# Adding expert results onto x2 in DRAM with an accumulating scatter, and keeping the down weights in SBUF

## What was changed

The scatter of a tile becomes an indirect DMA that adds onto DRAM. Its target is sum_d, where the attention part now stores x2, with two spare tiles behind it for empty rows. As two tiles of different experts can hold the same token, a send waits for the send before it where the expert changes, and for the one three back elsewhere (`landed`). The token field becomes one number in place of eight per slot. All down weights are loaded and split once ahead of the tiles, and each tile copies its expert's part: the high part on ScalarE as before, the low part on VectorE, where GpSimd subtracted it before. The last part loads sum_d and h1 only, keeps five steps in flight in place of four, and moves the small operations around the root from GpSimd to VectorE.

```diff
-            def low_down(t, older):
...
-                nc.gpsimd.tensor_tensor(wd_l[t.quad][:], wd[t.quad][:, 0:WD], wd_h[t.quad][:].bitcast(F32), ALU.subtract
-                                        ).then_inc(s["wl_ready"], 1)
+            def send(t):
+                pool.wait_ge(s["picked"], t.n + 1)
+                pool.wait_ge(s["gated"], t.n + 1)
+                if not isinstance(t.n, int):
+                    settled = pool.value_load(landed_i[0:1, ds(t.n, 1)], min_val=64, max_val=32 * NT)
+                    pool.wait_ge(o_out[1 - t.par], settled)
+                elif t.n > 0:
+                    pool.wait_ge(o_out[1 - t.par], 64 * ((t.n + 1) // 2))
+                at_least(pool, s["pads"], t.n)
+                nc.gpsimd.tensor_tensor(send_pad[:], send_one[:], send_one[:], ALU.mult).then_inc(s["pads"], 1)
                 for a in range(4):
-                    pool.indirect_dma_start(o_d, bass.IndirectOffsetOnAxis(ap=dest[t.quad][:, a:a + 1], axis=0),
-                                            o_g[t.par][:, a, :], None).then_inc(o_out[t.par], 16)
+                    pool.indirect_dma_start(sum_d, bass.IndirectOffsetOnAxis(ap=dest[t.quad][:, a:a + 1], axis=0),
+                                            o_g[t.par][:, a, :], None, compute_op=ALU.add).then_inc(o_out[t.par], 16)
...
+                nc.gpsimd.tensor_tensor(all_l[:, e:e + 4, :], wd[:, e:e + 4, 0:WD], all_h[:, e:e + 4, :].bitcast(F32),
+                                        ALU.subtract).then_inc(s["down_low"], 1)
...
             def low_x(t):
+                expert = dve.value_load(owner_i[0:1, ds(t.n, 1)], min_val=0, max_val=EXPERTS - 1)
...
+                nc.vector.tensor_copy(wd_l[t.quad][:, :].unsqueeze(1), all_l[:, ds(expert, 1), :])
...
             def pick(t):
-                tt(fields[:], xg[b][:, :, EW:ROW].rearrange("p a (c e) -> p a c e", c=2),
-                   hot[:, ds(t.n, 1), :].unsqueeze(1).broadcast_to([P, 4, 2, EXPERTS]), ALU.mult
+                tt(fields[:], xg[b][:, :, EW:EW + EXPERTS], hot[:, ds(t.n, 1), :].broadcast_to([P, 4, EXPERTS]), ALU.mult
...
             def load(j):
-                sp.dma_start(parts[b][:].rearrange("p k c e -> p (k c e)"),
-                             o_d[2 * ROWS * j:2 * ROWS * (j + 1), :].rearrange("(p r) e -> p (r e)", p=P)
-                             ).then_inc(in_sems[b], 16)
-                sp.dma_start(x2[b][:].rearrange("p k e -> p (k e)"),
-                             x2_d[ROWS * j:ROWS * (j + 1), :].rearrange("(p r) e -> p (r e)", p=P)
+                sp.dma_start(y[b][:].rearrange("p k e -> p (k e)"),
+                             sum_d[ROWS * j:ROWS * (j + 1), :].rearrange("(p r) e -> p (r e)", p=P)
                              ).then_inc(in_sems[b], 16)
...
-                nc.vector.tensor_tensor(both[:], parts[d][:, :, 0], parts[d][:, :, 1], ALU.add).then_inc(s["both_ready"], 1)
...
-                nc.vector.tensor_tensor(y[b][:], both[:], x2[d][:], ALU.add).then_inc(s["y_ready"], 1)
```

More of the change, by code:

```diff
@@ L180, in stage_attention @@
         one_neg = sb("one_neg", [P, SUBS, 1])
+        unit = sb("unit", [P, SUBS, 1])
         gate_eps = sb("gate_eps", [P, SUBS, 1])
@@ L445, in gates @@
                 link(n + 11, tt(x2p[im.pair][:, :, EW:EW + EXPERTS], r8[2][:], wide(r1[7]), ALU.mult))
-                link(n + 12, tt(x2p[im.pair][:, :, EW + EXPERTS:ROW], second[:],
-                                token[0:TOK].broadcast_to([TOK, SUBS, EXPERTS]), ALU.add))
+                link(n + 12, tt(x2p[im.pair][:, :, EW + EXPERTS:ROW], unit[0:TOK].broadcast_to([TOK, SUBS, EXPERTS]),
+                                token[0:TOK].broadcast_to([TOK, SUBS, EXPERTS]), ALU.mult))
             def place(im):
@@ L476, in _ @@
             nc.gpsimd.memset(one_neg[:], -1.0).then_inc(s["const_chain"], 1)
+            nc.gpsimd.memset(unit[:], 1.0).then_inc(s["const_chain"], 1)
             nc.gpsimd.memset(gate_eps[:], GATE_EPS).then_inc(s["const_chain"], 1)
-            nc.gpsimd.memset(pair_rows[:], float(2 * SUBS * TOK)).then_inc(s["const_chain"], 1)
+            nc.gpsimd.memset(pair_rows[:], float(SUBS * TOK)).then_inc(s["const_chain"], 1)
             nc.gpsimd.memset(ones[:], 1.0).then_inc(s["const_chain"], 1)
@@ L481, in _ @@
                 nc.gpsimd.memset(run[:, 0, e:e + 1], float(e * region_rows(B))).then_inc(s["const_chain"], 1)
-            pool.wait_ge(s["const_chain"], 6 + EXPERTS)
+            pool.wait_ge(s["const_chain"], 7 + EXPERTS)
             def step(at):
@@ L874, in _ @@
             pe.wait_ge(s["w_split"], 8)
-            pe.wait_ge(s["const_chain"], 6 + EXPERTS)
+            pe.wait_ge(s["const_chain"], 7 + EXPERTS)
             pe.wait_ge(s["rows_in"], ROWS)
@@ L1162, in __init__ @@
         self.live = not isinstance(self.n, int) or 0 <= self.n < tiles
-AHEAD, BEHIND = 3, 2
+AHEAD, BEHIND = 2, 2
 def run_tiles(eng, tiles, step):
@@ L1179, in run_tiles, with stage_experts @@
         step(around(0, t))
-def stage_experts(nc, B, run, xs_d, o_d, down_k, up_w, tables, ident_d):
+def stage_experts(nc, B, run, xs_d, sum_d, down_k, up_w, tables, ident_d):
     NT = tile_count(B)
@@ L1198, in stage_experts @@
         zeros = sb("zeros", [P, 4 * ROW])
-        table = sb("table", [P, 4 * NT + NT + TH + 2 * EXPERTS])
+        table = sb("table", [P, 4 * NT + NT + TH + 2 * EXPERTS + NT])
         wu_f = sb("wu_f", [P, MT, E])
@@ L1213, in stage_experts @@
         owner_i = sb("owner_i", [P, NT], I32)
+        same, landed = sb("same", [P, NT]), sb("landed", [P, NT])
+        landed_i = sb("landed_i", [P, NT], I32)
         end_i = sb("end_i", [P, EXPERTS], I32)
         xg = [sb(f"xg{b}", [P, 4, ROW]) for b in range(2)]
-        wd = [sb(f"wd{b}", [P, WD + 2]) for b in range(4)]
+        wd = sb("wd", [P, EXPERTS, WD + 2])
+        wd_bias = [sb(f"wd_bias{b}", [P, 2]) for b in range(4)]
+        all_h, all_l = sb("all_h", [P, EXPERTS, WD], F32R), sb("all_l", [P, EXPERTS, WD], F32R)
+        send_one, send_pad = sb("send_one", [P, 1]), sb("send_pad", [P, 1])
         wd_h = [sb(f"wd_h{b}", [P, WD], F32R) for b in range(4)]
@@ L1225, in stage_experts @@
         o_g = [sb(f"o_g{b}", [P, 4, E]) for b in range(2)]
-        fields = sb("fields", [P, 4, 2, EXPERTS])
-        field = [sb(f"field{b}", [P, 4, 2]) for b in range(4)]
+        fields = sb("fields", [P, 4, EXPERTS])
+        gates = [sb(f"gates{b}", [P, 4, 1]) for b in range(4)]
         empty = sb("empty", [P, 4])
@@ L1235, in stage_experts @@
         experts_c = table[:, 5 * NT + TH:5 * NT + TH + EXPERTS]
-        bases_c = table[:, 5 * NT + TH + EXPERTS:]
+        bases_c = table[:, 5 * NT + TH + EXPERTS:5 * NT + TH + 2 * EXPERTS]
+        landed_c = table[:, 5 * NT + TH + 2 * EXPERTS:]
         ps_x = psum("ps_x", [P, 2, 512])
@@ L1240, in stage_experts @@
         ps_u = psum("ps_u", [P, 4, 512])
-        names = """load up_load consts up_split table_chain ends_ready tables_ready filled
-            turned xh_ready xl_ready wh_ready wl_ready picked pick_chain
+        names = """load up_load down_load down_high down_low bias_ready pads spared consts up_split table_chain ends_ready tables_ready filled
+            turned xh_ready xl_ready wh_ready picked pick_chain
             down_done z_ready zh_ready zl_ready up_done gated""".split()
@@ L1246, in stage_experts @@
         x_in = [sem(f"f_x_in{b}") for b in range(2)]
-        wd_in = [sem(f"f_wd_in{b}") for b in range(4)]
         o_out = [sem(f"f_o_out{b}") for b in range(2)]
@@ L1255, in _ @@
             sp.dma_start(ident[:, :], ident_d).then_inc(s["load"], 16)
+            sp.dma_start(wd[:], down_k.rearrange("e p c -> p e c")).then_inc(s["down_load"], 16)
             sp.dma_start(wu_f[:], up_w.rearrange("(m p) e -> p m e", p=P)).then_inc(s["up_load"], 16)
@@ L1262, in _ @@
                              ).then_inc(s["filled"], 16)
+            for b in range(2):
+                sp.dma_start(sum_d[B * N + b * TILE:B * N + (b + 1) * TILE, :].rearrange("(p a) e -> p (a e)", a=4),
+                             zeros[:, 0:4 * E]).then_inc(s["spared"], 16)
             sp.wait_ge(s["tables_ready"], 1)
@@ L1273, in load @@
                              xs_d[ds(row, TILE), :].rearrange("(p a) e -> p (a e)", a=4)).then_inc(x_in[b], 16)
[L1275 to L1279, removed]
             def step(at):
-                if at[3].live:
-                    load_down(at[3])
                 if at[2].live:
@@ L1311, in step @@
+            pool.wait_ge(s["consts"], 2)
+            for e in range(0, EXPERTS, 4):
+                pool.wait_ge(s["down_high"], e // 4 + 1)
+                nc.gpsimd.tensor_tensor(all_l[:, e:e + 4, :], wd[:, e:e + 4, 0:WD], all_h[:, e:e + 4, :].bitcast(F32),
+                                        ALU.subtract).then_inc(s["down_low"], 1)
             def step(at):
-                if at[2].live:
-                    low_down(at[2], at[-2])
                 if at[-2].live:
-                    send(at[-2], at[2])
```

(125 more changed lines are left out.)

29 lines of the change are left out of this document (8 added, 21 removed).

## The computation

```python
x2 = layernorm(h1)                                     # no gamma, no beta
sparse = top-2 of softmax(gelu(x2 @ w1 + b1) @ w2 + b2), normalised
z = gelu(einsum('bsh,ehd->bsed', x2, down_w) + down_b) # 192 -> 256
moe_out = sum over e of sparse[e] * (z[e] @ up_w[e])   # 256 -> 192
out = h1 + (layernorm(x2 + moe_out) * gamma + beta)
```

## The kernel as it stood

| | |
|---|---|
| median of 3 runs | 2520.28 us (2515.0 to 2522.84) |
| profiled execution: its own time, its span | 2509.83 us, 2508.0 us |
| TensorE / VectorE / ScalarE / GpSimd busy | 78% / 69% / 42% / 48% |
| bytes moved by DMA | 394.24 MB, mean 157 GB/s |
| HBM read / written | 250.10 MB / 139.82 MB |

### Its profile

How to read it: one execution, slowest core, us unless ns; L and a number is a source line. 1 busy time by engine, 2 the same in 40 slices (tenths; PEclk the granted TensorE clock), 3 DMA queues, 4 the chain that set the end, 5 groups by cost and what they waited for, 6 DMA issues and landing times. The chain is left out here.

```text
span 2508.0 us, 51732 instructions
## 1 busy us (share of the span) xinstructions
PE 1945.3 (78%) x16288; PEld 1602.9 (64%) x16289; DVE 1737.8 (69%) x4446; ACT 1043.1 (42%) x1657; POOL 1214.1 (48%) x2040
## 2 busy tenths in 40 slices
PE   2789988988888889888888888888817999997000
PEld 2677777777777677677767767776506888886000
DVE  2467777776677677677767667676426998996686
ACT  0134444444444344344434434444315666664222
POOL 1012444444444344443434434434454888887566
PEclk9899999999999999999999999997558999999555
DMA  4445555555555455555545555454235665554886
GB/s 140 132 123 143 137 161 151 153 145 153 135 152 144 133 152 140 153 141 140 154 129 143 151 139 144 133 135 101 56 118 174 191 193 187 184 192 137 323 323 253
DMA packets 198740, 394.24 MB, mean 157 GB/s; under 512 B 45264, under 2 KB 139088, under 8 KB 187856
## 3 DMA queue, kind: packets, MB, share of 16 engines
q1 hardware_dynamic: 161616, 333.93, 45.8%
q0 software_dynamic: 36864, 57.15, 7.4%
HBM read 250.10 MB, written 139.82 MB: 155 GB/s over the span
## 5 line engine op out<-in xcount | busy, mean ns | idle before, releaser
L647 PE MATMUL ps_tok<-w_tok,xk 128*98 128x192 f32 x3072 | 590.0, 336 | 81.2 <-DMA k_aug<-key_rows 44.6
L988 DVE TENSOR_REDUCE maxes<-ps_m 114x4 f32<-114x912 f32 x384 | 422.6, 1100 | 315.2 <-PE ps_m L698 314.9
L647 PEld LDWEIGHTS ps_tok<-w_tok,xk 128*98 128x98 f32 x3072 | 482.3, 168 | 126.5 <-issue 84.7
L547 ACT ACTIVATE probs<-ps_e 114x912 f32<-114x912 f32 x384 | 356.2, 928 | 362.3 <-PE ps_e L722 326.2
L471 POOL DMA_INDIRECT xs_d<-x2p,slot x256 | 294.0, 1148 | 72.4 <-issue 72.4
L1306 POOL DMA_INDIRECT o_d<-o_g,dest x256 | 257.0, 1004 | 71.0 <-issue 53.6
L698 PE MATMUL ps_m<-k_aug,q_aug 49*114 49x228 f32 x1536 | 154.1, 279 | 74.4 <-DMA k_aug<-aug_d 73.8
L400 POOL TENSOR_TENSOR var_eps<-mv,eps 114x2 f32<-114x2 f32 x64 | 12.6, 196 | 397.5 <-DVE mv L1029 397.5
L742 PE MATMUL ps_oy<-probs,v 114*32 114x228 f32 x3072 | 199.3, 380 | 1.2 <-DVE o_n L1007 0.6
L722 PE MATMUL ps_e<-q_aug,k_aug 50*114 50x228 f32 x1536 | 185.2, 320 | 16.7 <-issue 15.1
L722 PEld LDWEIGHTS ps_e<-q_aug,k_aug 50*114 50x114 f32 x1536 | 109.2, 179 | 101.2 <-issue 77.8
(11 more groups left out here) (237 smaller groups left out, 5059.1 us busy)
## 6 DMA issues: line engine op xcount, KB each, us to landing
xk<-in_x_k SPq DMA_DIRECT2D x64, 1176.0 KB, 5.4
aug_d<-qk_c SPq DMA_DIRECT2D x256, 171.0 KB, 3.3
xg<-xs_d SPq DMA_DIRECT2D x64, 544.0 KB
q_aug<-aug_d SPq DMA_DIRECT2D x128, 171.0 KB, 3.6
k_aug<-aug_d SPq DMA_DIRECT2D x128, 171.0 KB, 4.1
parts<-o_d SPq DMA_DIRECT2D x19, 1152.0 KB, 6.8
wd<-in_down_k SPq DMA_DIRECT2D x64, 257.0 KB, 3.0
q_aug<-aug_d SPq DMA_DIRECT2D x128, 85.5 KB, 3.3
```

What stands on the lines that cost most here:

```text
L547: nc.scalar.activation(probs[:, t, pp:pp + 2].rearrange("p a e n -> p e a n"), pair_scores(ps_e), ACT.Exp, scale=SCALE).then_inc(s["exp_do ...
L647: mm = pe.matmul(ps_tok[0:PT, t * E:(t + 1) * E], xk[b][:, k, t * PT:(t + 1) * PT], w_tok[:, k, :], start=(k == 0), stop=(k == KC + KH - 1))
L988: nc.vector.tensor_reduce(maxes[im.par][:, t, :, pp:pp + 2], pair_scores(ps_m), AX.X, ALU.max).then_inc(s["max_read"], 1)
```

## A guess before measuring

It took the last part as bound by transfers, VectorE close behind, and the expert part's TensorE as 95% busy. 2520 - 76 (last part) + 30 (expert part) = 2474, taken as 2472 us, range 2435 to 2530.

## Timing with the edit

Slower: a run takes 3.8% more time than it did.

The kernel after takes 2613.05 us (median of 4 runs, 2603.82 to 2614.04), against 2517.64 us before on the same chip. The ratio is 1.0375, with a 95% interval of 1.0335 to 1.0414: 95 us slower, where 48 us faster had been forecast.

A forecast was written before the change was run, and what follows sets the result against it.

The forecast's parts named there:

- the price list of the expert part: Expert part: VectorE copy 10 us, splitting weights 6, waits at expert changes 10, later landing 4; together 30 us added.
- later landing: Expert part: adding in DRAM lands a little later, mostly hidden by the earlier send; 4 us allowed.
- The strongest way to the other side: Expert part: accumulating scatters land 2.5 us later or issue as much dearer; dest delays VectorE 1.5 us a tile; 2550 us.
- the waits of a send for the landing of the one before it: Expert part: where the expert changes, a scatter waits for the one before to land; seven times 1.5 us, 10 us.
- The last part: End of kernel, transfer-bound: about 196 us falls to 120 as 33.6 MB of 56 MB remain; 76 us saved.
- some 88 us: Last part: VectorE's remaining work after both adds, 37.8 and 28.3 us, are removed.
- The idle time of 46.5 us: Last part: read as VectorE's one long idle stretch, ending on the load of h1.
- The count of 68 tiles: Expert part: 68 tiles of 7.0 us each, used to price the VectorE copy at 0.15 us a tile, 10 us.
- Splitting all weights ahead: Before the first tile: GpSimd needs 10.4 us to split the full down-weight table, of which 6 us show.
- The copy on VectorE: Expert part: copying 512 elements put at 0.4 us, partly hidden behind TensorE; 0.15 us a tile, 10 us over all.

## Afterwards

### Why the prediction was wrong

**The main cause.** The tiles of the expert part became longer because GpSimd, which issues the scatters, needs 1.56 us for an accumulating scatter where a plain one takes 0.96 us, and it had no room for it. With four scatters a tile, a tile went from 6.4 to 8.4 us in the mean. With the four scatters as plain copies again, which leaves the addition out and keeps everything else of the change, the kernel took 2475.2 us, 138 us less than with the change and 44 us less than before it. With six plain scatters a tile, so that GpSimd issues about as long but nothing is added in DRAM, it took 2620.3 us, as with the change (2613.1 us). So nearly all of the price is GpSimd's time to issue, not the addition or its landing.

**The step that failed** is the price list of the expert part, 30 us in all. It took the subtraction of 1.3 us a tile off GpSimd, put no longer issue on it, and allowed "4 us" in all for later landing, hidden by the earlier send. The part became 128.4 us longer, and making the scatters plain again gave back 138 us. Two things were missed:

- The sum did not ask whether an accumulating scatter is issued at the price of a plain one; only the prediction's own way to the other side named it. In the mean an issue went from 1.00 to 1.64 us, some 2.5 us for the four of a tile, against 1.3 us taken away. An ordinary tile became 1.5 us longer, some 95 us over 63 tiles.
- GpSimd's own load has no place in the sum, which weighs TensorE (18.99 of 20 us) and VectorE (18.46). GpSimd's busy share stood lower, 16.71 of the same 20 us. But the profile does not count the 0.3 us between two issues. Between the first and last issue before the change, GpSimd had two rests of about 1 us and no others above 0.36 us, with tiles of 6.4 us. It was as full as TensorE.

A smaller term of the same list failed too: the waits of a send for the landing of the one before it. Seven of 1.5 us were put down, 10 us. There were 13, 27.3 us in all: five at changes of expert, and eight in the second, the third and the last six tiles, where the kernel waits whatever the expert. With GpSimd full they lie on the path. Together with the longer ordinary tiles they make up 122 of the 128.4 us. They stay with plain scatters (21.4 us), so the addition is not their cause.

**The strongest way to the other side** was that each accumulating scatter lands 2.5 us later or costs GpSimd as much more to issue, so that the wait in dest holds VectorE back by 1.5 us a tile, 100 us in all. It was right in kind, and an ordinary tile did become 1.5 us longer. But the path was another: 0.6 us more for each issue filled GpSimd. Its sum has a slip: 100 us on top of the forecast of 2472 us are 2572 us, not 2550. VectorE's wait for landed scatters did grow as described there (from 12.5 us to 101.8 us in 220 us), but as a consequence: it came back at 95.7 us in 200 us with six plain scatters a tile. With the wait moved to a later place in VectorE's program alone the kernel took 2621.4 us, no less than with the change.

**The last part** was right in its mechanism and too high in its gain: 76 us forecast, 32.5 us in the traces (182.6 to 150.1 us). Some 13 of the missing 43.5 us are the start: the old part was counted from 2312 us, but it begins at 2325.4 us. The rest is the bound. Transfers should have set 5.2 us a step (99 us over 19 steps); a step took 7.2 us in the mean. VectorE asked GpSimd for the root of a step (crstd, 2.36 us in most steps) and waited for it before it began the next one; then its own cshift, on 128x6 elements, took 2.56 us beside the 2.60 us of y_g (the weighing with gamma) on GpSimd. The sum of busy times on VectorE, "some 88 us", held neither the round trip nor this, and it does not follow from the trace: VectorE was busy for 132 us in the part before, and without the two adds (37.8 and 28.3 us) that leaves 66. It was 113 us after, of which the 19 cshift alone were 46.3. With cshift moved one step later in VectorE's order the mean step took 5.8 us and the part 127 us, near the forecast 120, though the medians (2609.4 against 2613.05 us) do not show the gain. The prediction had named the three small operations leaving GpSimd, and not where the shift went. The idle time of 46.5 us that it read as one stretch of VectorE was 18 waits, the longest 21.2 us.

**Smaller terms.** The count of 68 tiles was wrong, here and in the description of the kernel: 256 issues of four a tile are 64, and a tile took 6.4 us, not 7.0. The first tile began 33.3 us into the expert part in place of 29.9. Splitting all weights ahead, put at 6 us, was not what it waited for: GpSimd was done with it at 1895.7 us, the load of the first tile was issued at 1901.8 us, and TensorE waited for that load until 1905.1 us. Why the load came later was not tested. The copy on VectorE takes 0.41 us as estimated. VectorE also got more room than thought: the tiny operation `instead` took 1.68 us on average beside the subtraction on GpSimd, and 0.16 us once that was gone.

**What the rest of the change was worth.** With plain scatters the kernel was 44 us faster than before the change. In its trace the last part is again 150.1 us, 32.5 less than before, and the expert part 440.2 us, 19.6 less; the attention part was 16.9 us longer. An ordinary tile took 5.7 us in place of 6.4. The subtraction had left a full GpSimd and VectorE had more room, and TensorE ran at 100%; no run separates these.

### What to carry to other kernels

Read an issuing engine by its time line, not by its busy share: where the only gaps are the same 0.3 us before each issue, the engine is full, and each issue has to be priced with its gap. Before a plain DMA becomes an accumulating one, price its issue, and compare that with what the saved loads bring where they are saved; here 2.0 us on each of 64 tiles, 1.5 of it in the ordinary ones and the rest in waits between sends, outweighed a last part shorter by 32.5 us. A long wait on a landing says who was last, not why: put the supposed cost in by itself (six plain issues in place of four accumulating ones) and see whether the wait follows.

### What the runs showed of the hardware

An accumulating indirect DMA of 128 rows of 768 bytes took GpSimd 1.547 us at the least and 1.557 us in the median (mean 1.641), a plain one 0.957 and 0.965 us in the same place (mean 1.059). It also made three times the packets. From 2100 to 2280 us, the software queue of the kernel before, with 112 issues, and of the kernel after, with 89:

```profile
q0 software_dynamic: 5380, 11.02, 16.2%
```

```profile
q0 software_dynamic: 12672, 8.66, 43.2%
```

These are 48 and 142 packets an issue, and the share of the sixteen DMA engines that the queue took went from 16.2% to 43.2% for fewer bytes. With plain scatters in the kernel after it was 17.0%. That more packets are what makes the issue longer was not tested. The Trainium skill, DMA: Bandwidth & Descriptors, section "SWDGE vs HWDGE vs iDMA", says that accumulation during a DMA is to be had from GpSimd only, and that software on GpSimd works the descriptors out. The trace agrees in so far as GpSimd issues these scatters and is itself busy longer for each, 1.557 us in place of 0.965.

Operations of VectorE and GpSimd stretched each other in three places. On VectorE, `instead` took 1.90 us beside the subtraction on GpSimd (it ended at 2108.81 us, the subtraction at 2108.78) and 0.16 us without it, and cshift took 2.56 us beside y_g and 0.17 us in the first step (2471.37 us), where no y_g ran. On GpSimd, crstd took 2.36 us beside y_o of VectorE and 1.32 us without it. The Trainium skill, SBUF — State Buffer, section "SBUF: two separate sides", says that the two engines share one pair of ports under an exclusive lock, which an operation of VectorE with two SBUF inputs wants too when GpSimd's operation reads SBUF, and that the loser waits for the whole instruction. The traces agree: in all three places the operation of VectorE has two SBUF inputs and that of GpSimd reads SBUF. The stretched ones end, within 0.05 us, where the other engine's operation ends, `instead` and cshift, or are longer by 1.04 us where y_o still had 1.18 us to run, crstd.
